# A four-layer kernel on one core: the last layer's first-half results stored by slot and gathered by token, and the layer before it in nine steps a group

## The diff under test

The result tiles of the first half's 39 blocks are no longer scattered by GpSimd to rows by token. SyncE stores each block as it lies to a new tensor by slot (`YD`), and GpSimd gathers each group's rows by the slot numbers it has already (`gather_z`, 8 indirect DMAs a group, 64 in all): one in each step of the second half's blocks from the fifth on, the rest after the last scatter. The second half's results go the old way. Four groups of the first half are summed during the second half's blocks, not eight, and the last twelve are summed at the end in the order LAST; the second half's eight row loads go to eight buffers of their own, laid over the experts' weights. The offsets of the layer between are changed so that a group's logits come at step 9, not 12, of its sequence; groups 13 and 14 had 11 and have 9, and group 15 keeps its own table. Renamed semaphores are left out.

```diff
@@ -71,6 +71,7 @@
     XB = [nc.dram_tensor(f"xb_slots{p}", [nb * BLK, D], F32, kind="Internal").ap() for p, nb in enumerate(NBB)]
     YB = [nc.dram_tensor(f"yb_slots{p}", [nb * BLK, D], F32, kind="Internal").ap() for p, nb in enumerate(NBB)]
     XD = nc.dram_tensor("xd_slots", [ND * BLK, RW], F32, kind="Internal").ap()
+    YD = nc.dram_tensor("yd_slots", [D0[1] * BLK, D], F32, kind="Internal").ap()
     ZD = nc.dram_tensor("zd_rows", [2 * T + 2 * ND * BLK, D], F32, kind="Internal").ap()
 
 
...
@@ -99,8 +100,8 @@
     def step_of(name, g):
         return next(k for (n, k), gs in UNITS.items() if n == name and g in gs)
 
-    OFF = dict(combine=0, stats=0, nb=1, apply=1, t1=2, scaled=3, graph=4, resid=6, statsd=6, nbd=8, applyd=8,
-               t2=9, logit=10, lg=12)
+    OFF = dict(combine=0, stats=0, nb=1, apply=1, t1=2, scaled=3, graph=4, resid=5, statsd=5, nbd=6, applyd=6,
+               t2=7, logit=8, lg=9)
     OFF_LAST = dict(stats=0, nb=1, apply=1, t1=2, scaled=3, graph=4, resid=5, statsd=5, nbd=7, applyd=7,
                     t2=8, logit=9, lg=10)
     FIRST = {0: AT[("B", 0, 30)], 1: AT[("B", 0, 37)]}
...
@@ -108,7 +109,7 @@
     FIRST[15] = AT[("D", 0, 1)]
     for g, k in FIRST.items():
         for name, o in (OFF if g < 15 else OFF_LAST).items():
-            place(name, g, k + (11 if (name, g) in (("lg", 13), ("lg", 14)) else o))
+            place(name, g, k + o)
 
     ROUTER = dict(stats_r=0, nb_r=2, apply_r=3, rturn=4, rfirst=5, rsecond=6, rlg=7)
     for i in range(QB):
...
@@ -137,7 +138,11 @@
     CHOOSE_B = {AT[("R", q, 0)]: q for q in range(3)}
     CHOOSE_B[step_of("rlg", G - 1)] = 3
     RANKS_D = {step_of("lg", PD[q][1] - 1) + 1: q for q in range(2)}
-    FINAL = {AT[("D", 0, D0[1] + 5 + 4 * g)]: g for g in range(*PD[0])}
+
+    EARLY = 4
+    FINAL = {AT[("D", 0, D0[1] + 7 + 8 * (g + 1))]: g for g in range(EARLY)}
+    LAST = [8, 9, 4, 10, 11, 12, 13, 5, 14, 15, 6, 7]
+    ORDER = list(range(EARLY)) + LAST
 
     ctx = ExitStack()
     with ctx:
...
@@ -232,6 +237,8 @@
         nv2_sb = yg_flat[0:RANK, 1536:1536 + N]
         ZW = NT * 2 * D
         zg = [yg_flat[:, 0:ZW], yg_flat[:, ZW:2 * ZW], fs_flat[:, 0:ZW], fs_flat[:, ZW:2 * ZW]]
+
+        zl = [early[:, k * ZW:(k + 1) * ZW] for k in range(PD[1][1] - PD[1][0])]
         ft = sb("ft", [P, 2, NT, D])
         fTc = sb("fTc", [P, 2, N])
         fTd = sb("fTd", [P, N])
...
@@ -373,6 +381,10 @@
         def held(k, ring, n):
 
             return len([j for j in range(n) if j % ring == k])
+
+        def stored_d(k, n):
+
+            return held(k, NY, NB) + held(k, LZ, n)
 
         W_FIRST_A, W_IN, WD_IN = 16 * 6, 16 * 12, 16 * 2
 
...
@@ -444,26 +456,29 @@
                     sp.wait_ge(d_scat[p], scat_total(p, PD))
                 if j >= LX:
                     sp.wait_ge(e_tp, j - LX + 1)
-                    sp.wait_ge(e_ix, j - LX + 1)
+                    if j - LX >= D0[1]:
+                        sp.wait_ge(e_ix, j - LX + 1 - D0[1])
                 sp.dma_start(xbD[:, j % LX, :, :],
                              XD[j * BLK:(j + 1) * BLK, :].rearrange("(t p) d -> p t d", p=P)).then_inc(dx_in[j % LX], 16)
 
+            def store_d(j):
+                sp.wait_ge(e_y, j + 1)
+                sp.dma_start(YD[j * BLK:(j + 1) * BLK, :].rearrange("(t p) d -> p t d", p=P),
+                             ybD[:, j % LZ, :, :]).then_inc(y_out[j % LZ], 16)
+
             def load_z(g):
-                p = part_of(g, PD)
-                if g == PD[p][0]:
+                n = g - PD[1][0]
+                if n == 0:
                     for k in range(LZ):
-                        sp.wait_ge(z_out[k], 16 * BT * held(k, LZ, D0[p + 1]))
-                if g == 0:
-                    sp.wait_ge(g_used, PB[-1][1])
-                    sp.wait_ge(c_gp, G)
-                if g >= 4:
-                    sp.wait_ge(x_done, g - 3)
-                sp.dma_start(zg[g % 4].rearrange("p (c w) -> p c w", c=NT),
+                        sp.wait_ge(z_out[k], 16 * BT * (held(k, LZ, ND) - held(k, LZ, D0[1])))
+                if n >= 4:
+                    sp.wait_ge(z_in[n % 4], 16 * (n // 4))
+                sp.dma_start(zl[n].rearrange("p (c w) -> p c w", c=NT),
                              ZD[2 * N * g:2 * N * (g + 1), :].rearrange("(c p j) d -> p c (j d)", p=P, j=2)
-                             ).then_inc(z_in[g % 4], 16)
+                             ).then_inc(z_in[n % 4], 16)
 
             def store_x(g):
-                sp.wait_ge(x_done, g + 1)
+                sp.wait_ge(x_done, ORDER.index(g) + 1)
                 sp.dma_start(out[g:g + 1].rearrange("b (c p) d -> p (b c) d", p=P),
                              xgroup(g).rearrange("p (c d) -> p c d", c=NT)).then_inc(x_out, 16)
 
...
@@ -481,25 +496,22 @@
 
                     sp.wait_ge(a_res, NQ)
                     for r in range(NY):
-                        sp.wait_ge(by_out[r], 16 * held(r, NY, NB))
+                        sp.wait_ge(y_out[r], 16 * held(r, NY, NB))
                     sp.dma_start(W1b, W1p).then_inc(wd_in, 16)
                     sp.dma_start(W2b, W2p).then_inc(wd_in, 16)
                 if kind == "D":
                     for n in (range(6) if i == 0 else (i + 5,)):
                         if n < ND:
                             load_d(n)
-                if k in FINAL:
-                    load_z(FINAL[k])
-                    if FINAL[k] > 0:
-                        store_x(FINAL[k] - 1)
-            a, b = PD[1]
-            store_x(a - 1)
-            for g in range(a, a + 4):
+                    if 3 <= i < D0[1] + 3:
+                        store_d(i - 3)
+                if k - 1 in FINAL:
+                    store_x(FINAL[k - 1])
+            store_x(EARLY - 1)
+            for g in range(*PD[1]):
                 load_z(g)
-            for g in range(a, b):
+            for g in LAST:
                 store_x(g)
-                if g + 4 < b:
-                    load_z(g + 4)
             sp.wait_ge(x_out, 16 * G)
 
         @block.gpsimd
...
@@ -604,6 +616,24 @@
                                             bass.IndirectOffsetOnAxis(ap=idx[:, j % 12, t:t + 1], axis=0),
                                             ybD[:, j % LZ, t, :], None).then_inc(z_out[j % LZ], 16)
 
+            def gather_z():
+
+                for k in range(LZ):
+                    pool.wait_ge(y_out[k], 16 * stored_d(k, D0[1]))
+
+                pool.wait_ge(g_used, PB[-1][1])
+                pool.wait_ge(c_gp, G)
+                for g in range(*PD[0]):
+                    if g >= 4:
+                        pool.wait_ge(x_done, ORDER.index(g - 4) + 1)
+                    z = zg[g % 4].rearrange("p (c j d) -> p c j d", c=NT, j=2)
+                    for c in range(NT):
+                        for j in range(2):
+                            pool.indirect_dma_start(z[:, c, j, :], None, YD[:, :],
+                                                    bass.IndirectOffsetOnAxis(ap=slotD[:, j, g * NT + c:g * NT + c + 1], axis=0)
+                                                    ).then_inc(z_gath[g % 4], 16)
+                            yield
+
             def some_of(work, n):
                 for _ in range(n):
                     if next(work, 0) == 0:
...
@@ -611,7 +641,7 @@
 
             for g in range(QB):
                 power_a(g)
-            more = iter(())
+            more, back = iter(()), gather_z()
             for k, (kind, p, i) in enumerate(PLAN):
                 if kind == "A" and i == 0 and p < 3:
                     if p >= 1:
...
@@ -642,13 +672,16 @@
                     last = AT[("D", 0, 0 if q == 0 else D0[1])]
                     rate = -(-2 * NT * (PD[q][1] - PD[q][0]) // (last - k))
                     rate = max(rate, 4)
-                if kind == "D" and i >= 3:
+                if kind == "D" and i >= D0[1] + 3:
                     scatter_z(i - 3)
+                    if i >= D0[1] + 5:
+                        some_of(back, 1)
                 some_of(more, rate if kind != "A" and k - 1 >= min(RANKS_D) else 0)
                 if kind == "D" and i in D0:
                     some_of(more, 10 ** 6)
             scatter_z(ND - 2)
             scatter_z(ND - 1)
+            some_of(back, 10 ** 6)
 
         @block.tensor
         def _(pe):
...
@@ -1671,20 +1704,29 @@
                                   lngb_sb[:, bass.ds(at_d[j], 1), 0:1].rearrange("p a b -> p (a b)"),
                                   lngb_sb[:, bass.ds(at_d[j], 1), 1:2].rearrange("p a b -> p (a b)"),
                                   ALU.mult, ALU.add).then_inc(e_xT, 1)
-                dve.scalar_tensor_tensor(out=idx[:, j % 12, :], in0=xbD[:, j % LX, :, D + 1], scalar=blkD[:, j:j + 1],
-                                         in1=xbD[:, j % LX, :, D], op0=ALU.not_equal, op1=ALU.add).then_inc(e_ix, 1)
+                if j >= D0[1]:
```

(29 more changed lines are left out.)

## The computation

```python
x = x + _L0_gnn_ref(_layernorm(x), adj, ...)        # graph convolution, two layers
x = x + _L0_ffn_ref(_layernorm(x), ...)             # 6 experts, top 2
x = x + _L1_gnn_ref(_layernorm(x), adj, adj, ...)   # x times 5 column factors, concatenated, @ W + b
x = x + _L1_ffn_ref(_layernorm(x), ...)             # 8 experts, top 2
...
def _L1_ffn_ref(x, Wr, br, ln_g, ln_b, W1, b1, W2, b2):    # 8192 tokens, D 128, H 512, E 8
    logits = xt @ Wr + br
    top_p, top_idx = top_k(softmax(logits), 2)
    weights = top_p / top_p.sum(-1)
    xe = xn[None] * ln_g[:, None] + ln_b[:, None]
    h = gelu(einsum('end,edh->enh', xe, W1) + b1)
    y = einsum('enh,ehd->end', h, W2) + b2
    out = (weights * y[top_idx]).sum(over the two experts)
```

## The kernel as it stood

| what | us |
|---|---|
| time, median of 3 runs (1014.8 to 1017.17) | 1015.31 |
| the profiled execution: its time | 1017.76 |
| the profiled execution: its span | 1015.6 |
| TensorE busy with matmuls | 884.0 (87%) |
| GpSimd busy | 441.2 (43%) |
| VectorE busy | 538.2 (53%) |
| share of the span on the chain that ended last: L594, the scatter into the last layer's slots | 12% |
| the same for L603, the scatter of results | 3% |

### Profiler output for the unedited kernel

How to read it: one execution, slowest core, us unless ns; L and a number is a source line. 1 busy time by engine, 2 the same in 40 slices (tenths; PEclk the granted TensorE clock), 3 DMA queues, 4 the chain that set the end, 5 groups by cost and what they waited for, 6 DMA issues and landing times.

```text
span 1015.6 us, 15963 instructions
## 1 busy us (share of the span) xinstructions
PE 884.0 (87%) x4920; PEld 677.4 (67%) x4920; DVE 538.2 (53%) x1863; ACT 425.2 (42%) x958; POOL 441.2 (43%) x498
## 2 busy tenths in 40 slices
PE   8999999998998789999987997997967689999970
PEld 3555555445766657777665766996966579999970
DVE  4772572706454557786666755557412134555527
ACT  3216052261766444656444553453421224444430
POOL 4121067571006524500006774364777777555550
PEclk9999898999999899999987998998997889999995
DMA  9999001210336352100001112121322134344318
GB/s 260 215 181 281 6 16 52 69 54 20 88 104 160 100 195 66 40 2 1 1 1 38 51 53 77 48 69 48 90 69 69 58 97 136 112 133 133 88 48 248
DMA packets 112820, 90.76 MB, mean 89 GB/s; under 512 B 11274, under 2 KB 103440, under 8 KB 112484
## 3 DMA queue, kind: packets, MB, share of 16 engines
q1 hardware_dynamic: 99556, 62.58, 24.9%
q0 software_dynamic: 13184, 27.16, 8.5%
HBM read 41.18 MB, written 48.53 MB: 88 GB/s over the span
## 4 chain that ended last, share of the span: by engine, by line
PE 62%; POOL 16%; DVE 9%; issue 8%; DMA 2%; ACT 2%; DVEq 0%; POOLq 0%; SPq 0%; ACTq 0%
POOL xd_slots L594 12%; PE bank L953 9%; PE bank L965 9%; PE bank L749 6%; PE bank L905 5%; PE bank L696 5%; POOL zd_rows L603 3%; PE bank L844 3%; PE bank L851 3%; PE bank L859 3%; DVE xs L1690 2%; PE bank L765 2%; PE bank L705 2%; PE bank L770 2%; PE bank L713 2%
## 5 line engine op out<-in xcount | busy, mean ns | idle before, releaser
L1249 ACT ACTIVATE mid<-bank,mid 128x256 f32<-128x256 f32 x312 | 130.6, 471 | 213.0 <-PE bank L953 211.3
L965 PE MATMUL bank<-early,mid 128*128 x1248 | 162.8, 287 | 32.4 <-DVE mid L1681 31.6
L603 POOL DMA_INDIRECT zd_rows<-mid,idx x156 | 151.5, 971 | 89.1 <-DVE mid L1681 51.2
L965 PEld LDWEIGHTS bank<-early,mid 128*128 128x128 f32 x1248 | 154.5, 201 | 35.5 <-issue 35.4
L594 POOL DMA_INDIRECT xd_slots<-FB,slotD x96 | 96.1, 1001 | 144.0 <-DVEq L1650 115.4
L953 PE MATMUL bank<-mid 128*128 128x256 f32 x624 | 154.3, 392 | 0.0
L953 PEld LDWEIGHTS bank<-mid 128*128 128x128 f32 x624 | 118.0, 200 | 13.8
L584 POOL DMA_INDIRECT ygx<-yb_slots,slotB x64 | 61.3, 957 | 137.2 <-DMA yb_slots<-early 77.9
L1681 DVE TENSOR_TENSOR mid<-bank,early 128x256 f32<-128x256 f32 x78 | 33.0, 424 | 126.4 <-DMA zd_rows<-mid,idx 73.2
L1559 DVE SCALAR_TENSOR_TENSOR xs<-bank,cB,xs 128x128 f32<-128x128 f32 x192 | 53.7, 341 | 53.7 <-PE bank L859 51.7
L569 POOL DMA_INDIRECT xb_slots<-FB,slotB x64 | 62.8, 982 | 25.2 <-issue 19.1
(11 more groups left out here) (217 smaller groups left out, 1404.7 us busy)
## 6 DMA issues: line engine op xcount, KB each, us to landing
xd_slots<-FB SPq DMA_DIRECT2D x12, 845.0 KB, 16.3
mid<-xd_slots SPq DMA_DIRECT2D x78, 130.0 KB, 2.3
xb_slots<-zeros SPq DMA_DIRECT2D x2, 2688.0 KB, 19.3
early<-xb_slots SPq DMA_DIRECT2D x42, 128.0 KB, 2.5
yb_slots<-early SPq DMA_DIRECT2D x42, 128.0 KB, 1.9
ygx<-zd_rows SPq DMA_DIRECT2D x8, 512.0 KB, 4.1
out<-xs SPq DMA_DIRECT2D x16, 256.0 KB
fs<-zd_rows SPq DMA_DIRECT2D x8, 512.0 KB, 4.7
```

The costliest lines, as they stand in the source:

```text
L603: pool.indirect_dma_start(ZD[:, :], bass.IndirectOffsetOnAxis(ap=idx[:, j % 12, t:t + 1], axis=0), ybD[:, j % LZ, t, :], None).then_inc(z_ ...
L965: ins = mm(outer[j % 2][:, t * D:(t + 1) * D], hT[:, j % 2, k, t * P:(t + 1) * P], W2b[:, bass.ds(e, 1), k * D:(k + 1) * D].rearrange("p a ...
L1249: act.activation(hT[:, j % 2, c, :], bank[1 + c // 2][:, (c % 2) * BLK:(c % 2 + 1) * BLK], ACT.Gelu, bias=W1s[:, j % LW, H + c:H + c + 1]) ...
```

## Timing with the edit

New time over old: 0.9546, so faster.

The changed kernel took 968.16 us (median of 4 runs, 966.11 to 970.34) beside 1015.05 us for the kernel before (4 runs, 1009.6 to 1017.17). The ratio is 0.9546, with a 95% interval of 0.9503 to 0.9589: 47 us less. The profiled execution has a span of 965.7 us for 1015.6. The forecast of 986 us had the direction right and the gain too small by 18 us.

A forecast was written before the change was run, and what follows sets the result against it. It took GpSimd's issues to bound the kernel around the eight experts up to 840 us, then TensorE. Gains of 6 us (ranking) and 40 (stores), with 17 given back in the tail: 1015 - 46 + 17 = 986 us, range 976 to 999.

The forecast's parts named there:

- First half's blocks: Between 700 and 840 us, TensorE did 95 us of work in 140; plain stores credited with 40 of these 45 us.
- The 5 us held back: Part of the 45 us before block 39 not credited, as the slots land just about when block 39 wants them.
- Block 0: Before the eight experts: ranking three steps earlier starts the first 64 issues about 14 us sooner, giving 6 us.
- Nine steps too tight: Layer between, strongest opposing case: TensorE waits some 4 us in each of 13 groups, about 1035 us; slower given 0.05.
- The tail: After the last scatter: 29 leftover gathers take 37 us; the tail costs 45 us against 28, giving back 17.
- GpSimd level with TensorE in the second half: Second half's blocks: one gather added a block makes GpSimd 3.78 us against 3.73, level; only 35 of 64 gathers fit.

## Review

### Why the prediction was wrong: the mechanism and the tail were right, the gain ahead of the eight experts was cut to a fifth

**The main cause of the measured outcome.** GpSimd, working through its issues in order, set the pace of the first half's blocks of the eight experts (blocks 0 to 38). It issues an indirect DMA every 1.26 us (0.96 busy, 0.30 between), and in these blocks it had 64 for the second half's slots and two a block for results. In the kernel before, TensorE stood 31.6 us behind result buffers whose scatters were not through. With the results stored by SyncE, the slots take 81 us instead of 119, and the stretch from block 0 to block 39 falls from 208.4 to 164.7 us: 27.5 us less idle time of TensorE, and 16.2 us less for about as many matmuls, as its mean granted clock rose from 0.91 to 0.98. With dummy gathers on GpSimd in the scatters' place, and the stores kept, the stretch was 207.9 us again and the kernel took 1019.35 us. With GpSimd's work only shared out otherwise (three slots a block and not four, results scattered as before), the wait moved from the result buffers to the slots and the kernel took 1029.72 us. The second cause is the nine-step table: alone it took the kernel to 990.71 us, with 27.3 us gained from the start of the layer between (the third layer, the first of its matmuls at L905) to block 0. The stores and gathers alone took it only to 996.25 us, as they cost 21.4 us at the end.

**Point by point.**

- *First half's blocks: forecast 40 us less, of 45 counted as more than their work.* Measured 43.7. The 5 us held back for slots that arrive just in time were hardly needed; the slots ended at 751 and block 39 started at 765. The 45 us were not all waiting, though: from 700 to 840 TensorE was idle 28.4 us and busy 111.6 with matmuls that take about 95 at the clock of the second half (an estimate: 660 of them, at the 143.0 us for 993 between 837 and 980). The other 17 were a granted clock of 0.88, and they came back with the waits.
- *Block 0: forecast 6 us earlier. Here the prediction failed.* Measured 27.8 us of the span from the layer between to block 0. The step said: the first 64 slots start about 14 us sooner, but TensorE only waited from 621 to 628 for them, so 6 us are all there is to win. That takes TensorE's time ahead of 621 for work. It wasn't: from 320 to 640 us the view of its waits has 41 us, only 5.3 of them for the slots, and 19 us after the change. Of the 27.8 us, 23.4 are idle time and 4.4 shorter matmuls (granted clock 0.97 for 0.94). The slots started 28 us sooner (510.3 for 538.3), not 14. With the nine steps but the ranking held three steps back the gain was 12.8 us; the earlier ranking gave the other 14.5. Both count because block 0 needs two chains to end, the slots' and TensorE's own, and the table shortened both.
- *Which waits, and why they went: open.* The turning for the router cost TensorE 10.6 us of waits before and 1.5 after, and the ranking's own matmuls and a six-expert step beside them 9.3 before and 3.7 after. Moving the turning one step earlier, in the twelve-step table, gained 2.8 us and left 9.2 us of waits in front of it. That two operations shared a bank in one step is argued and not shown.
- *Nine steps too tight, with waits of 4 us in each of 13 groups and about 1035 us, the forecast's other side: not seen.* (13 times 4 is 52, which makes 1038 by the forecast's own sum.) TensorE's longest wait in the stretch is 4.4 us, once, in a six-expert block and not in the layer between.
- *The tail: forecast 45 us after the last scatter for 28 before, 17 more.* Measured 45.3 (from 920.4 to 965.7) for 28.8, 16.5 more, with 29 gathers left over as counted.
- *GpSimd level with TensorE in the second half: too kind by 5 us.* I set 3.78 us a block against 3.73. The first 16 gathers, one a block, took 61.6 us (783.9 to 845.5), 3.85 us each. The last scatter so starts 12.1 us behind the last matmul of the blocks' first layer, and not 6.8 as before. With the 16.5 us of the tail this makes the 21.8 us that the end cost.

The sum of the forecast was -6 - 40 + 17 = -29; measured by the spans it is -27.8 - 43.7 + 21.8 = -49.7, and the one large error is the first term: 21.8 us too small.

**What the Trainium skill says beside it.** The page "DMA: Bandwidth & Descriptors", section "Latency and other measured facts", puts the first byte of a DMA issued from GpSimd at about 1 us and lays it to the software that emits it. No row here times a first byte; GpSimd's own record of such a DMA, 0.96 us for scatters and gathers alike, is near that figure. The page "Perfetto Trace Analysis", section "DMA Instruction — SWDGE (GPSIMD)", says that the record of such a DMA ends when its descriptors are written and not when its data have moved. By that rule the last sum must start later than the last record's end, and the trace agrees: the last gather's record ends at 957.99 us, and the sum that waits for it starts at 959.53.

### What to carry to other kernels

Where an engine in order stands on the critical path through its issues, count its issues per stage and not its busy share of the span: 43% for GpSimd hid a stretch where some 95 issues of 1.26 us set the pace, and plain stores from another queue were worth 44 us there. They cost 22 us at the end, in gathers, so that alone they won 18.0 us. When something starts earlier and its consumer seems busy until then, look at the consumer's own waits further back before cutting the gain down to the last gap: the same table may shorten both chains. A stretch longer than its work at full clock is not all waiting: 17 of the 45 us between 700 and 840 were slower matmuls. And where work moves from a bound stage to one that is nearly full, expect a slot that looks level (3.78 against 3.73 us) to come out a little over, and the remainder to stand at the end.

### What the runs showed of the hardware that was not expected

- A gather that nobody waits for costs as much GpSimd time as a scatter on the path: 952 ns (median of 78) against 965 for the scatters of the changed kernel. With 78 of them the kernel is 51 us slower (1019.35 for 968.16), 39.4 of it one wait of TensorE for data.
- After that wait eight matmuls of the blocks' first layer took 3.12 us where they take 1.89 elsewhere, and two blocks on they took 1.89 again (808.24). The granted clock was 0.50, the lower of TensorE's two levels (1.2 GHz), from 760 to 800, where TensorE was busy 4.71 of 40 us. From 800 to 840 its mean was 0.97, nearly all at the upper level (1.00, 2.4 GHz). So idle time costs twice here: of the 43.7 us won between block 0 and block 39, 16.2 were shorter matmuls.

```profile
760.00:800.00 40.00, 4.71 (x20) 4.23 (x21) 0.75 (x3) 0.00 (x0) 29.75 (x32) 0.50 0.28 80
...
799.54 3.12 PE L1001 MATMUL bank<-mid 128*128 128x256 f32 x8
```

- Giving the waiting side a smaller share did not help: with three slots a block instead of four, GpSimd's busy time is the same (439.8 for 441.2 us), and the kernel 15 us slower.
